# Tokens held as channel by token from load to store, mixing operands laid out by the host, identity folded into layer 0's weights

## What was changed

The host gives the tokens as channel by token and takes the output so. It also lays out the conditions as mixing columns (in the first load, with the adapters), as a block matrix beside layer 1's weights, and as a broadcast in the second load. TensorE's transposes and VectorE's preparation go. The identity is added to layer 0's base weights, so that the residual comes out of the product, and ScalarE adds the bias. GpSimd does half of the adapter mix. Layer 3's last product swaps its operands and its identity product goes; VectorE adds bias and residual. The order of the calls changes as shown.

```diff
@@ -21,13 +21,15 @@
+HEAD = 2 * C + B
+_WIDTHS = [B * E, C, C, 1, 1, (2 * HC + 1) * E]
...
@@ sync @@
-            sp.dma_start(condb[:, :], cond.rearrange("b e -> (b e)").partition_broadcast(128)).then_inc(cond_in, 16)
-            for h in range(2):
-                sp.dma_start(x_in[:, HALF * h:HALF * (h + 1), :],
-                             x[HALF * h:HALF * (h + 1), :, :].rearrange("b s c -> s b c")).then_inc(x_loaded[h], 16)
-            sp.dma_start(w1_sb[:, :, :], w1.rearrange("g (oh ol) t -> (g oh) ol t", ol=OL)).then_inc(w1_in, 16)
-            for n in range(3):
+            sp.dma_start(x_t[:, 0:N], x[:, 0:N]).then_inc(x_loaded[0], 16)
+            sp.dma_start(w1_sb[:, :], w1[:, :]).then_inc(w1_in, 16)
+            sp.dma_start(shared_sb[:, 0, :], shared[:, 0, :]).then_inc(shared_in[0], 16)
+            sp.dma_start(x_t[:, N:2 * N], x[:, N:2 * N]).then_inc(x_loaded[1], 16)
+            for n in (1, 2):
                 sp.dma_start(shared_sb[:, n, :], shared[:, n, :]).then_inc(shared_in[n], 16)
...
-                sp.dma_start(out[bass.DynSlice(b, 1), :, :].rearrange("o s c -> (o s) c"),
+                sp.dma_start(out[bass.DynSlice(b, 1), :, :].rearrange("o c s -> (o c) s"),
@@ gpsimd @@
-            pool.memset(seg[:, :], 1.0).then_inc(pool_step, 1)
...
+            pool.wait_ge(head_in, 16)
+            pool.tensor_tensor(b_mix[:, HALF:B, :], b_sb.unsqueeze(1).broadcast_to([128, HALF, C]),
+                               wcol[:, HALF:B].unsqueeze(2).broadcast_to([128, HALF, C]),
+                               ALU.mult).then_inc(b_mixed[1], 1)
@@ scalar @@
-            for h in range(2):
-                act.wait_ge(xt_done, h + 1)
-                act.activation(x_t[:, N * h:N * (h + 1)], bank[h][:, :], ACT.Copy).then_inc(xt_ready, 1)
+            act.dma_start(head_sb[:, :], head[:, :]).then_inc(head_in, 16)
+            act.dma_start(rest_sb[:, :], rest_in[:, :]).then_inc(rest_landed, 16)
+            def stream1(h):
+                act.wait_ge(x1_done, h + 1)
+                act.activation(x1_t[:, N * h:N * (h + 1)], bank[h][:, :], ACT.Identity, bias=b0col).then_inc(x1_ready, 1)
             act.wait_ge(shifted_ready, 1)
             act.activation(expo[:, :, :], shifted[:, :, :], ACT.Exp).then_inc(expo_ready, 1)
-            for n in range(3):
-                act.wait_ge(shared_in[n], 16)
-                act.activation(shared_h[:, n, :], shared_sb[:, n, :], ACT.Copy).then_inc(sh_high, 1)
+            round_shared(0)
+            round_shared(1)
+            act.wait_ge(rest_landed, 16)
+            stream1(0)
+            stream1(1)
+            round_shared(2)
...
-            def copy_out(b, q):
...
@@ vector @@
-            then(dve.tensor_tensor(segcond[:, :, :], cond3, over_b(seg[:, :]), ALU.mult))
-            then(dve.reduce_sum(wcol[:, :], segcond[:, :, :], axis=AX.X))
...
-            dve.tensor_tensor(mix1[:, :, :], wcol[:, :].unsqueeze(2).broadcast_to([128, B, OH]),
-                              over_b(delta[:, :]), ALU.mult).then_inc(mix_ready, 1)
+            dve.wait_ge(head_in, 16)
+            dve.tensor_tensor(b_mix[:, 0:HALF, :], b_sb.unsqueeze(1).broadcast_to([128, HALF, C]),
+                              wcol[:, 0:HALF].unsqueeze(2).broadcast_to([128, HALF, C]),
+                              ALU.mult).then_inc(b_mixed[0], 1)
+            dve.wait_ge(consts, 2)
+            dve.wait_ge(rest_landed, 16)
+            dve.tensor_tensor(base_i[:, :], base_t, ident[:, :], ALU.add).then_inc(base_ready, 1)
...
-                dve.tensor_tensor(p0[:, HALF * h:HALF * (h + 1), :], bank[3 + h][:, :].rearrange("c (b o) -> c b o", o=C),
-                                  base_t.unsqueeze(1).broadcast_to([C, HALF, C]), ALU.add).then_inc(p0_ready, 1)
+                dve.scalar_tensor_tensor(p0[:, HALF * h:HALF * (h + 1), :], bank[3 + h][:, :].rearrange("c (b o) -> c b o", o=C),
+                                         SCALING, base_i[:, :].unsqueeze(1).broadcast_to([C, HALF, C]),
+                                         ALU.mult, ALU.add).then_inc(p0_ready, 1)
...
             weights0(0)
-            route_second()
             weights0(1)
-            stream1(0)
+            route_first()
             weights1(0)
             weights1(1)
-            stream1(1)
+            leave_first()
+            route_second()
...
-            def residual_bias(b, q):
-                dve.wait_ge(x3_ready, b + 1)
-                dve.tensor_scalar(x3b_t[:, q, :], x3_t[:, q, :], bsel[:, 2 * HC, bass.DynSlice(b, 1)], None,
-                                  ALU.add).then_inc(x3b_ready, 1)
+            def result(b, q):
+                dve.wait_ge(out_done, b + 1)
+                dve.wait_ge(x3_ready, b + 1)
...
+                dve.scalar_tensor_tensor(out_sb[:, q, :], out_bank(b)[:, 0:S], bsel[:, 2 * HC, bass.DynSlice(b, 1)],
+                                         x3_t[:, q, :], ALU.add, ALU.add).then_inc(out_ready, 1)
...
             halve3(B - 1)
-            residual_bias(B - 1, 1)
             gated3(B - 1)
+            result(B - 2, 0)
             silu_gate3(B - 1, parts=HC)
+            result(B - 1, 1)
@@ tensor @@
-            turn_x(0)
             mix0(0)
-            turn_x(1)
             mix0(1)
-            product0(0)
             mix1_part(0)
             mix1_part(1)
+            product0(0)
             product0(1)
             product1(0)
             product1(1)
...
-                pe.matmul(out_ps[:, 0:C], x3b_t[:, q, :], ident[:, :], is_transpose=True, start=True, stop=False)
...
-                    mm = pe.matmul(out_ps[:, 0:C], hid3[:, c, :], w3[:, q, 2, C * c:C * (c + 1)],
-                                   start=False, stop=(c == HC - 1))
+                    mm = pe.matmul(out_ps[:, 0:S], w3[:, q, 2, C * c:C * (c + 1)], hid3[:, c, :],
+                                   start=(c == 0), stop=(c == HC - 1))
...
             shared_high(1, 0)
+            shared_high(1, 1)
             shared_low(0, 0)
             shared_low(0, 1)
-            shared_high(1, 1)
...
@@ host @@
+    mix1 = _np.zeros((E, OH, B, OH), cond.dtype)
+    for j in range(OH):
+        mix1[:, j, :, j] = cond.T
...
-        "in_x": of("x"),
+        "in_x": of("x").transpose(2, 0, 1).reshape(C, B * S),
+        "in_head": _np.concatenate([of("L0_cond_As").reshape(128, C), _np.swapaxes(of("L0_cond_Bs"), 1, 2).reshape(128, C),
+                                    _np.repeat(cond.T, R, axis=0)], axis=1),
...
+        "in_w1": _np.concatenate([of("L1_cond_weight").reshape(E, OL, OH, C).transpose(0, 2, 1, 3).reshape(128, MIX),
+                                  mix1.reshape(128, B * OH)], axis=1),
...
-    return _run(nc, [arrays], core_ids=[0]).results[0]["out_x"]
+    return _np.swapaxes(_run(nc, [arrays], core_ids=[0]).results[0]["out_x"], 1, 2)
```

More of the change, by code:

```diff
@@ L21, with build @@
 LOWEST = -3.0e38
-_WIDTHS = [C, C, C, C, 1, 1, (2 * HC + 1) * E]
-SMALL_PARTS = [(sum(_WIDTHS[:n]), width) for n, width in enumerate(_WIDTHS)]
-SMALL = sum(_WIDTHS)
+HEAD = 2 * C + B
+_WIDTHS = [B * E, C, C, 1, 1, (2 * HC + 1) * E]
+REST_PARTS = [(sum(_WIDTHS[:n]), width) for n, width in enumerate(_WIDTHS)]
+REST = sum(_WIDTHS)
+MIX = OL * C
 WARM = 8
-def build(nc, x, cond, small, w1, shared, skill, layer3, out):
+def build(nc, x, head, rest_in, w1, shared, skill, layer3, out):
     fp32, fp32r, i32 = mybir.dt.float32, mybir.dt.float32r, mybir.dt.int32
@@ L77, in build @@
         wsel = sb("wsel", [128, B * TOP_K])
-        x_in = sb("x_in", [S, B, C])
-        small_sb = sb("small_sb", [128, SMALL])
-        a_sb, b_sb, base_t, mask_t, b0col, b1col, bias3 = (small_sb[:, at:at + n] for at, n in SMALL_PARTS)
+        head_sb = sb("head_sb", [128, HEAD])
+        a_sb, b_sb, wcol = head_sb[:, 0:C], head_sb[:, C:2 * C], head_sb[:, 2 * C:HEAD]
+        rest_sb = sb("rest_sb", [128, REST])
+        condb, base_t, mask_t, b0col, b1col, bias3 = (rest_sb[:, at:at + n] for at, n in REST_PARTS)
         bias_t = bias3.rearrange("p (n e) -> p n e", e=E)
+        base_i = sb("base_i", [128, C])
         warm = sb("warm", [128, 128])
-        w1_sb = sb("w1_sb", [128, OL, C])
+        w1_sb = sb("w1_sb", [128, MIX + B * OH])
+        mix1 = w1_sb[:, MIX:MIX + B * OH]
         p1 = sb("p1", [C, B, C])
@@ L109, in build @@
         hid3 = sb("hid3", [128, HC, S])
-        out_sb = sb("out_sb", [S, 2, C])
+        out_sb = sb("out_sb", [C, 2, S])
         bank = [ctx.enter_context(nc.psum_tensor(f"bank{n}", [128, 512], fp32)) for n in range(8)]
@@ L119, in build @@
         up3_ps = bank[7]
[L122 removed]
+        head_in, rest_landed = sem("head_in"), sem("rest_landed")
         x_loaded = [sem("x_loaded0"), sem("x_loaded1")]
@@ L132, in build @@
         consts = sem("consts")
-        delta_ready = sem("delta_ready")
+        base_ready = sem("base_ready")
         dve_step = sem("dve_step")
[L135 to L138, removed]
+        routed, shifted_ready, expo_ready = sem("routed"), sem("shifted_ready"), sem("expo_ready")
```

(67 more changed lines are left out.)

41 lines of the change are left out of this document (13 added, 28 removed).

## The program it belongs to

```python
x = x + (x @ W_base.T + b_base + 2 * einsum('bter,eor,be->bto', einsum('btc,erc->bter', x, As), Bs, cond))
x = x + (einsum('bnt,bot->bno', x, einsum('bg,got->bot', cond, weight * mask)) + bias)
# layer 2: shared MLP, and the two experts of 8 with the largest softmax(cond), weights normalised
mlp = lambda x, g, u, d: (gelu(x @ g) * (x @ u)) @ d        # 128 -> 512 -> 128
x = x + sum(w[b, e] * mlp(x, skill[e]) for e in top2(cond[b])) + mlp(x, shared)
# layer 3: one expert, argmax(cond), 128 -> 256 -> 128
x = x + ((silu(x @ Wu[e].T + bu[e]) * (x @ Wg[e].T + bg[e])) @ Wd[e].T + bd[e])
```

## Where the time went without the edit

| what | before |
|---|---|
| time, median of 3 (lowest to highest) | 95.04 us (94.91 to 95.31) |
| span of the profiled execution | 92.3 us |
| TensorE busy | 84.8 us (92%) |
| VectorE busy | 55.6 us (60%) |
| ScalarE, GpSimd busy | 30.0 us, 15.2 us |
| TensorE's share of the chain that ended last | 64% |
| VectorE's share of that chain | 23% |
| granted clock, 0 to 84.5 us | 1.00 |

### Its profile

The page is one execution under the profiler, slowest core; times in us unless marked ns, Lnnn a source line. Parts: engine busy times, 40 slices in busy tenths (PEclk is TensorE's granted clock), DMA queues, the critical chain, the costliest instruction groups (busy, mean ns, idle before and its releaser), DMA issues.

```text
span 92.3 us, 1974 instructions
## 1 busy us (share of the span) xinstructions
PE 84.8 (92%) x636; PEld 78.6 (85%) x636; DVE 55.6 (60%) x129; ACT 30.0 (32%) x57; POOL 15.2 (16%) x21
## 2 busy tenths in 40 slices
PE   5919986999999899999999999999999999999970
PEld 5905876788888699999999999999999999999850
DVE  2079997999999644344653654554555455454770
ACT  2204940077444742022312412412412412412131
POOL 5000690009383882000000000000000000000000
PEclk9999999999999999999999999999999999999996
DMA  0699128899600000088779789998888999607010
GB/s 9 162 337 365 59 37 327 302 363 416 256 13 0 0 0 0 0 245 260 210 304 309 248 256 295 341 345 309 229 273 277 330 303 326 233 20 199 0 32 28
DMA packets 6680, 18.51 MB, mean 200 GB/s; under 512 B 784, under 2 KB 3088, under 8 KB 6672
## 3 DMA queue, kind: packets, MB, share of 16 engines
q1 hardware_dynamic: 6384, 18.12, 58.2%
q10 hardware_dynamic: 288, 0.28, 1.0%
HBM read 17.88 MB, written 0.52 MB: 199 GB/s over the span
## 4 chain that ended last, share of the span: by engine, by line
PE 64%; DVE 23%; DMA 5%; issue 3%; ACT 2%; DVEq 0%
PE bank L645 31%; PE bank L655 15%; PE bank L669 7%; DVE hid L454 5%; DMA condb<-in_cond 5%; PE bank L687 4%; PE bank L585 2%; DVE p L370 2%; DVE p L364 1%; DVE wsel L435 1%; DVE b_mix L346 1%; DVE hot L417 1%; PE bank L616 1%; DVE prob L421 1%; DVE gate L490 1%
## 5 line engine op out<-in xcount | busy, mean ns | idle before, releaser
L645 PE MATMUL bank<-x_t,pair_w 128*128 128x128 f32 (+1 forms) x256 | 31.3, 275 | 0.3 <-DVE hid L454 0.3
L645 PEld LDWEIGHTS bank<-x_t,pair_w 128*128 128x128 f32 x256 | 29.9, 192 | 0.8 <-issue 0.7
L456 DVE SCALAR_TENSOR_TENSOR hid<-gelu,wsel,bank 128x512 f32<-128x512 f32 x16 | 12.0, 748 | 22.9 <-PE bank L645 21.7
L275 ACT ACTIVATE gelu<-bank 128x512 f32<-128x512 f32 x24 | 14.2, 593 | 22.6 <-PE bank L645 15.8
L655 PE MATMUL bank<-hid,pair_w 128*128 128x128 f32 x128 | 16.9, 275 | 0.0
L655 PEld LDWEIGHTS bank<-hid,pair_w 128*128 128x128 f32 x128 | 15.7, 192 | 0.1
L253 POOL TENSOR_TENSOR hid_l<-hid,hid_h 128x512 fp32r<-128x512 f32 x8 | 10.2, 1287 | 11.0 <-ACT hid_h L302 11.0
L669 PE MATMUL bank<-x_t,w 128*128 128x128 f32 x64 | 8.7, 276 | 0.0
L287 ACT ACTIVATE tanh<-half 128x256 f32<-128x256 f32 (+1 forms) x9 | 3.5, 393 | 13.9 <-DVE half L483 13.9
L669 PEld LDWEIGHTS bank<-x_t,w 128*128 128x128 f32 x64 | 7.9, 192 | 0.1
L302 ACT ACTIVATE hid_h<-hid 128x512 fp32r<-128x512 f32 x8 | 5.0, 630 | 5.2 <-DVE hid L454 5.1
(11 more groups left out here) (78 smaller groups left out, 84.9 us busy)
## 6 DMA issues: line engine op xcount, KB each, us to landing
pair_w<-in_skill SPq DMA_DIRECT2D x16, 768.0 KB, 6.0
w<-in_layer SPq DMA_DIRECT2D x8, 384.0 KB, 6.1
shared_sb<-in_shared SPq DMA_DIRECT2D x3, 256.0 KB, 6.8
x_in<-in_x SPq DMA_DIRECT2D x2, 256.0 KB, 5.6
w_sb<-in_w SPq DMA_DIRECT2D x1, 512.0 KB, 6.5
out_x<-out_sb SPq DMA_DIRECT2D x8, 64.0 KB, 4.7
small_sb<-in_small ACTq DMA_DIRECT2D x1, 149.0 KB, 5.2
small_sb<-in_small ACTq DMA_DIRECT2D x1, 128.0 KB, 4.7
```

Source lines behind the costliest of these rows:

```text
L275: act.activation(gelu[:, n, :], ps[:, :], ACT.Gelu_apprx_tanh).then_inc(gelu_ready, 1)
L456: dve.scalar_tensor_tensor(hid[:, n, :], gelu[:, n, :], wsel[:, bass.DynSlice(weight, 1)], u_ps[n][:, :], ALU.mult, ALU.mult).then_inc(hid ...
L645: mm = pe.matmul(ps[:, S * t:S * (t + 1)], pair_w[:, slot, n, 128 * t:128 * (t + 1)], x2_t[:, columns(b)], start=True, stop=True)
```

## A guess before measuring

Bounds: a VectorE chain in the prologue, then dense TensorE from about 16.8 us. From 95.04 us, minus 1.7 (prologue), minus 0.66 (loop), plus 0.15 (tail), gives 92.8 us, range 91.7 to 94.0 us.

## On the chip

The kernel now needs 2.8% less time.

The changed kernel takes 92.28 us (median of 4, 92.08 to 92.43). Its ratio to the kernel before is 0.9723, 95% interval 0.9687 to 0.9758, so about 2.6 us went by the ratio (2.8 us by the medians). Any kernel has some slower executions, 1.5% or more above its fastest: the ratios leave them out, the medians keep them, and where too few others are left no ratio is given. The profiled spans differ by 2.0 us (92.3 and 90.3 us). The stages of the two traces account for those 2.0 us. Of the 22 executions of the kernel before that ran beside the experiments 16 had spans of 92.6 to 93.3 us and the other six 94.1 to 94.9 us, so its profiled one was a short one.

The account below looks back on a forecast made before the run.

Parts of the forecast that it names:

- The dense part starts 1.7 us earlier: Prologue: VectorE free at 14.3 us, so TensorE's dense part begins near 15.1 instead of 16.8 us, 1.7 us saved.
- The masked products: Prologue, VectorE: two masked products taken at 2.06 us, ahead of the second projection.
- The allowance for VectorE's waits on GpSimd: Prologue: 1.2 us of stalls allowed, as later routing steps meet GpSimd's subtractions and its half of the mix.
- The terms up to the second projection: VectorE's queue from 5.5 us summed to 11.1 us; with 0.4 us for landings, projection near 11.5 instead of 14.74 us.
- The adapters were expected at 5.5 us: Prologue: VectorE starts when the adapters land, put at 5.5 us.
- The later routing steps will meet GpSimd's subtractions and its new half of the mix: Prologue: VectorE's routing stalls beside GpSimd's subtractions of about 1.25 us each and its half mix; 1.2 us allowed.
- Removing the identity products saves 0.66 us in the loop: Loop, TensorE: eight identity products of 0.11 us go, six of them in dense stretches, 0.66 us saved.
- The tail loses 0.15 us: Tail, VectorE: last-but-one batch's result delays the last gating about 0.3 us, bias addition goes; 0.15 us lost on balance.
- The strongest way to slower, late expert loads: Prologue: VectorE's stalls and expert loads some 3 us later eat its gain, TensorE waits: 95.8 us; slower given chance 0.02.

## Review

### Why the prediction was right, and where its terms were wrong

Main cause of the measured 2.6 us: the prologue. TensorE's dense part started at 14.90 us and not at 16.75 us, 1.85 us of the 2.0 us by which the profiled spans differ; the loop gave 0.66 us more, and the shared stage and the end took 0.5 us back. In the prologue 2.0 us of arithmetic on the conditions, 0.6 us of layer 0's residual and 0.8 us of masked products left the chain that ended last, and so did the 2.05 us of TensorE's second projection. Against that the first VectorE work on this chain starts 0.7 us later (5.96 and not 5.24 us), as it waits for the second load, the routing steps hold 4.9 us of it instead of 3.1 us, and base plus identity (0.3 us) and the last conversion (0.8 us) came in.

The runs with one part put back give prices beside the changed kernel. They are read from single profiles and do not add up to the 1.85 us exactly.

- **Unit stride in layer 1's masked products.** VectorE wrote every eighth float before, and read the mask so, and took 2.06 us for the pair; the changed order of the output channels makes it 1.29 us. With the old order put back alone they took 2.08 us, and the kernel 93.32 us against 92.28 us. The products stand on the chain in the kernel before and in the changed one, where VectorE has no gap behind them, so the 0.8 us counts in full there. That the dense start moved by this amount is not shown: with the old order it came at 16.84 us, but TensorE's mix took 3.75 us in that profile in place of some 2 us, and the routing steps met GpSimd at other points. The duration agrees with the Trainium skill, "SBUF — State Buffer", section "Door 1: The DMA port swizzle", by which SBUF is organised in lines of 16 bytes and each access that goes on to a new line is penalised: every float here was 32 bytes from the last.
- **The broadcast load.** The load that copied the conditions to 128 partitions stood first in SyncE's queue. With the arithmetic on the conditions and this load put back, the adapters landed 4.8 us after issue, with the arithmetic alone 3.7 us; the dense start moved from 15.46 to 16.03 us and the lowest time from 92.60 to 93.21 us, 0.6 us each. With this load the adapters landed 4.7 and 4.8 us after issue in two kernels, without it 3.1 to 4.3 us in nine.
- **The arithmetic itself.** Put back alone it cost 0.1 us of dense start (15.36 to 15.46 us): VectorE has to wait for the second load anyway.
- **The order of the routing.** It hid the 2.05 us projection and lost it again: the routing steps grew by 1.8 us on the chain, and the conversion behind them came in with 0.8 us. With the old order put back the dense start was 15.55 us, against 15.94 us in a variant with the new order and equal landings, so the new order gained nothing.
- **Layer 0's residual.** It held 0.55 us of VectorE's chain before and is ScalarE's now. It was not put back alone, so its share is argued only.

Point by point:

- *The dense part starts 1.7 us earlier.* 1.85 us in the profiles. The size was right, but by luck, as the terms behind it were not. The masked products were kept at 2.06 us and took 1.29 us, an error of 0.77 us. The allowance for VectorE's waits on GpSimd was 1.2 us, all of it behind the masked products, and the three slow routing steps lost (1.03 + 1.20 + 1.08) - 3 x 0.23 = 2.6 us, two of them ahead of these products. The terms up to the second projection add up to 11.2 us, not 11.1 us. The adapters were expected at 5.5 us and were used at 3.98 us, but the second load, usable only at 5.96 us, then gated VectorE. These errors happened to cancel almost: the projection started at 11.75 us where 11.5 us was forecast, the dense part at 14.90 us where 15.1 us was.
- *The later routing steps will meet GpSimd's subtractions and its new half of the mix.* Right in mechanism for the subtractions; the half mix ended at 5.57 us and met no routing step, and two of the three steps that met a subtraction were early ones. With GpSimd's subtractions left out the three steps took 0.21, 0.22 and 0.23 us. With the tokens loaded in pieces of 512 bytes only two steps met GpSimd, the dense start was 13.76 us and the time 91.51 us, the lowest median of all variants. The Trainium skill, "SBUF — State Buffer", section "SBUF: two separate sides", says that a VectorE operation in a 2-port mode, or with two SBUF inputs beside a GpSimd operation that reads SBUF, and GpSimd's operation take a shared port pair in turns, each holding it for a whole instruction. The traces agree for the routing steps with two SBUF inputs that end with a subtraction. A step with one SBUF input, the conversion to integers, waited too: 1.03 us beside a subtraction in the run with the smaller pieces, 0.18 us in the changed kernel; no run shows whether it ran in a 2-port mode. The traces agree with the rule as well for an operation with one input in PSUM: in the run with the broadcast load put back, the second masked product took 0.69 us beside a subtraction of GpSimd, no longer than alone.
- *Removing the identity products saves 0.66 us in the loop.* Exactly that: 43.70 to 43.04 us, and 0.67 us back when the end of layer 3 was put back. The whole kernel took 93.78 us then. The profiled span was 1.5 us longer, 1.04 us of it by a later dense start (15.94 us) whose first load had landed late; another 0.4 us of the time lie outside the span, and why is open.
- *The tail loses 0.15 us.* 0.14 us by the chain: from the last full expert product to the last copy 8.28 us before, 8.42 us after, and 8.29 us with the old end put back.
- *Missed: the shared stage.* The prediction gave no price to the move of one pair of high products ahead of the low products that complete step 0. The stage became 0.32 us longer (14.94 to 15.26 us), and with the old order of these products 0.26 us came back: the first gelu then started 1.92 us after the dense start and not 2.37 us, in a stage in which VectorE is busy 14.1 of 15.3 us.
- *The strongest way to slower, late expert loads.* It did not come. The expert loads were issued at 15.14 us, 2.7 us later than before (12.42 us), and the first expert product waited 0.5 us for VectorE's hidden product and for no load. In another execution of the changed kernel an expert load was late by 0.9 us, but far behind, at 58 us in the loop.

The forecast was 92.8 us, the measurement 92.28 us. By the profiles the stages give 1.85 + 0.66 - 0.32 - 0.19 = 2.0 us, where the forecast's terms gave 2.2 us. About 0.6 us of the measured gain is not in the difference of the two profiles. Of 22 executions of the kernel before beside the experiments 16 had spans of 92.6 to 93.3 us and none a shorter one, while its profile had 92.3 us; the changed kernel's first four had 90.3 to 90.6 us.

### What to carry to other kernels

Before moving arithmetic to the host, look at what the engine then waits for: here 2 us of arithmetic filled a wait and were worth 0.1 us, while the small broadcast load that fed it was worth some 0.6 us and the stride of one pair of products 0.8 us. Small VectorE steps beside GpSimd's long ones cost up to a whole GpSimd operation each, so place them in GpSimd's gaps: the one variant whose steps fell so by chance was the fastest, 91.51 us. Price a swap of two products in the queue by when the first consumer behind them can start.

### What the hardware showed that was not expected

- A load of 32 KB made of 128 copies of 256 bytes, first in its queue, delayed loads of two queues by 1.1 to 2.4 us in one pair of profiles: the adapters from 3.7 to 4.8 us after issue, layer 1's weights from 4.7 to 7.1 us.
- Token loads in smaller pieces made the kernel faster: 91.51 us against 92.48 us for the changed kernel run again, as they shifted GpSimd's work in time.
- The four passes of the adapter mix on TensorE took 1.96 to 2.39 us in some profiles and 3.73 to 3.75 us in three others, half the speed, while the granted clock of these stretches is given as 1.00. TensorE had idled 0.6 to 1.1 us before it in the three slow ones, and up to 1.9 us in the fast ones, so the length of the gap does not tell them apart. What does is open.
- The same load of the same kernel landed 3.2 us after issue in one execution and 3.6 us in another; in variants with the same first loads it took up to 4.3 us.
